# Attention weights by distance: one plain skewed load a pair and transposes on TensorE in place of two transposed loads

### What is the reference?

```python
# per sequence, 16 heads of d = 64; x is [2048, 1024]
q, k, v = split(layernorm(x) @ w_attn)
rel = tril(t - s)                                   # distance, 0 above the diagonal
att = q @ k.T / 8 + einsum('td,tsd->ts', q, embk[rel])
att = softmax(where(s <= t, att, -inf))
y = att @ v + einsum('ts,tsd->td', att, embv[rel])  # embv by distance
x = x + concat_heads(y) @ w_proj
x = x + max_prob * expert_mlp(layernorm(x))         # 1 of 8 experts a token, relu MLP, width 2048
```

### What was edited?

The store to `bm` is no longer skewed: a row holds its weights by key, behind 128 zeros, and only those zeros are written beforehand. The skew moves to the load: one plain transfer a pair reads each row one element further along, so that a column of `bt_sb` is a distance and queries stay on the partitions. TensorE then transposes it like `p_sb`, as one more group (`REL`) of the step eight back, behind the groups of the step two back; it is evicted to `pt_sb` through the same two PSUM buffers and three SBUF buffers, and the product with `evr_sb` is made in the place of a product with v.

```diff
--- before.py
+++ after.py
@@ -29,6 +29,7 @@
 NSLOT = 8
 R_AHEAD = 9
 Y_LAG = 8
+REL = 2
 NB = 15
 NA = 8
 XW = 1040
@@ -96,18 +97,18 @@
                 order.append(("r", n + R_AHEAD, c))
             if c == 0 and 0 <= n - 1 < NV:
                 order.append(("exp", n - 1, 0))
-            if c in groups:
-                order.append(("t", (n - 2, c), 0))
+
+            group = (n - 2, c) if c in groups else (n - Y_LAG, REL) if c == len(groups) and 0 <= n - Y_LAG < NV else None
+            if group:
+                order.append(("t", group, 0))
                 if pending:
                     order.append(("av", pending, 0))
-                pending = (n - 2, c)
-        if n == NV + 2:
+                pending = group
+        if n == NV + Y_LAG:
             order.append(("av", pending, 0))
-        w = n - Y_LAG
-        if 0 <= w < NV:
-            order.append(("yrel", w, 0))
-            if w % 8 == 7:
-                order.append(("ys", w // 16, w % 16 // 8))
+        w = n - Y_LAG - 1
+        if 0 <= w < NV and w % 8 == 7:
+            order.append(("ys", w // 16, w % 16 // 8))
         if n % 2 == 0:
             m = n // 2
             if m + 2 < NU:
@@ -241,7 +242,6 @@
         s_pw = [sem(f"s_pw{k}") for k in range(4)]
         s_bt = [sem(f"s_bt{k}") for k in range(3)]
         s_av = sem("s_av")
-        s_yr = sem("s_yr")
         s_ysd = sem("s_ysd")
         s_ys = sem("s_ys")
 
@@ -367,9 +367,13 @@
             o = v % 4 * T
             return p_sb[:, o + a:o + b]
 
-        def bt(v):
-            o = v % 6 * ND
-            return bt_sb[:, o:o + ND]
+        def group(key):
+
+            v, g = key
+            i = v // 16
+            if g == REL:
+                return bt_sb[:, v % 6 * ND:v % 6 * ND + distances(i)]
+            return pw(v, g * 1024, min((g + 1) * 1024, (i + 1) * 128))
 
         def sums(v):
 
@@ -474,8 +478,7 @@
                 sp.dma_start(out=rs[n * 128:(n + 1) * 128, 128 + ND:WR], in_=neg_sb[:]).then_inc(s_neg, 16)
                 sp.dma_start(out=rs[n * 128:(n + 1) * 128, 0:128], in_=zero_sb[:, 0:128]).then_inc(s_neg, 16)
             for n in range(NSLOT * 2):
-                sp.dma_start(out=bm[n * 128:(n + 1) * 128, :].rearrange("p (n c) -> p n c", n=2),
-                             in_=AP(zero_sb[:].tensor, 0, [[WR // 2, 128], [0, 2], [1, WR // 2]])).then_inc(s_zero, 16)
+                sp.dma_start(out=bm[n * 128:(n + 1) * 128, 0:128], in_=zero_sb[:, 0:128]).then_inc(s_zero, 16)
             sp.wait_ge(s_fill, 2)
             for b in range(2 * NB):
                 sp.dma_start(out=xs_w[b * 128:(b + 1) * 128, :], in_=fill_sb[:].bitcast(I32)).then_inc(s_xsz, 16)
@@ -511,19 +514,18 @@
                     if u == 0:
                         sp.wait_ge(s_zero, N_NEG)
                     if u >= NSLOT:
-                        sp.wait_ge(s_bt[(u - NSLOT) % 3], count(u - NSLOT, 3, 32))
-                    sp.dma_start(out=AP(bm.tensor, slot + WR - 1 - nn, dram_skew),
+                        sp.wait_ge(s_bt[(u - NSLOT) % 3], count(u - NSLOT, 3))
+                    sp.dma_start(out=AP(bm.tensor, slot + 128, [[WR, 128], [128 * WR, 2], [1, nn]]),
                                  in_=AP(p_sb[:].tensor, (u % 2) * 2 * T + lo, [[4 * T, 128], [T, 2], [1, nn]])
                                  ).then_inc(s_pw[u % 4], 16)
                 elif kind == "bt":
                     sp.wait_ge(s_pw[u % 4], count(u, 4))
                     if u >= 3:
-                        sp.wait_ge(s_yr, 2 * u - 4)
-                    for hh in range(2):
-                        row = ((u % NSLOT) * 2 + hh) * 128
-                        sp.dma_start(out=bt(2 * u + hh)[:, 0:nd].rearrange("p (k t) -> p k t", t=128),
-                                     in_=bm[row:row + 128, 128 + ND - nd:128 + ND], transpose=True
-                                     ).then_inc(s_bt[u % 3], 16)
+                        tbank_ready(sp, ("t", (2 * u - 5, REL)))
+
+                    sp.dma_start(out=AP(bt_sb[:].tensor, (u % 3) * 2 * ND, [[6 * ND, 128], [ND, 2], [1, nd]]),
+                                 in_=AP(bm.tensor, slot + 1 + nn - nd, [[WR + 1, 128], [128 * WR, 2], [1, nd]])
+                                 ).then_inc(s_bt[u % 3], 16)
                 elif kind == "xl":
                     if i >= 2:
                         sp.wait_ge(s_spill[i % 2], 16 * (i // 2))
@@ -645,8 +647,7 @@
         def copy_group(eng, copy, key):
 
             n = grp_no[key]
-            v, g = key
-            w = min(8, v // 16 + 1 - 8 * g) * 128
+            w = group(key).shape[1]
             k = tbank_ready(eng, ("t", key))
             if n >= 3:
                 eng.wait_ge(s_av, n - 2)
@@ -740,7 +741,7 @@
                     i = u
                     tot = sum_sb[:, (i % 2) * 16 + 8 * b:(i % 2) * 16 + 8 * b + 8]
                     inv = ysc_sb[:, b * 16:b * 16 + 8]
-                    dve.wait_ge(s_yr, 16 * i + 8 * b + 8)
+                    dve.wait_ge(s_av, grp_no[16 * i + 8 * b + 7, REL] + 1)
                     if i >= 1:
                         tbank_ready(dve, ("yt", i - 1))
                     dve.reciprocal(inv, tot).then_inc(s_ysd, 1)
@@ -911,8 +912,11 @@
                     pe.matmul(ps_s[k][:, 0:e - a], qT(u), kT(u, a, e), start=True, stop=True).then_inc(s_full[k], 1)
                 elif kind == "t":
                     v, g = u
-                    pe.wait_ge(s_exp, v + 1)
-                    transposes(("t", u), pw(v, g * 1024, (g + 1) * 1024), min(8, v // 16 + 1 - 8 * g))
+                    if g == REL:
+                        pe.wait_ge(s_bt[v // 2 % 3], count(v // 2, 3))
+                    else:
+                        pe.wait_ge(s_exp, v + 1)
+                    transposes(("t", u), group(u), group(u).shape[1] // 128)
                 elif kind == "av":
                     v, g = u
                     i, h = divmod(v, 16)
@@ -922,20 +926,16 @@
                     if opens and i >= 1:
                         pe.wait_ge(s_ys, 2 * (i - 1) + h // 8 + 1)
                     o = (grp_no[u] % 3) * 1024
-                    for j in range(min(8, i + 1 - 8 * g)):
-                        col = (8 * g + j) * C + h * 64
+                    nt = group(u).shape[1] // 128
+                    for j in range(nt):
+                        if g == REL:
+                            val = evr_sb[:, (8 - nt + j) * 64:(9 - nt + j) * 64]
+                        else:
+                            val = v_sb[:, (8 * g + j) * C + h * 64:(8 * g + j) * C + (h + 1) * 64]
                         ins = pe.matmul(ps_y[h // 8][:, (h % 8) * 64:(h % 8 + 1) * 64], pt_sb[:, o + j * 128:o + (j + 1) * 128],
-                                        v_sb[:, col:col + 64], start=(opens and j == 0), stop=False, skip_group_check=True)
+                                        val, start=(opens and j == 0), stop=(g == REL and h % 8 == 7 and j == nt - 1),
+                                        skip_group_check=True)
                     ins.then_inc(s_av, 1)
-                elif kind == "yrel":
-                    i, h = divmod(u, 16)
-                    nt = distances(i) // 128
-                    pe.wait_ge(s_bt[u // 2 % 3], count(u // 2, 3, 32))
-                    for j in range(nt):
-                        ins = pe.matmul(ps_y[h // 8][:, (h % 8) * 64:(h % 8 + 1) * 64], bt(u)[:, j * 128:(j + 1) * 128],
-                                        evr_sb[:, (8 - nt + j) * 64:(9 - nt + j) * 64], start=False,
-                                        stop=(h % 8 == 7 and j == nt - 1), skip_group_check=True)
-                    ins.then_inc(s_yr, 1)
                 elif kind == "yt":
                     pe.wait_ge(s_ys, 2 * u + 2)
                     transposes(("yt", u), y_sb[:], 8)
@@ -1070,7 +1070,7 @@
                         for m in range(4):
                             gp.wait_ge(s_pw[m], count(NU - 4 + m, 4))
                     if j == 3 and k == FP - 4:
-                        gp.wait_ge(s_yr, NV)
+                        gp.wait_ge(s_av, len(grp_no))
                     w = 16384 // FP
                     gp.dma_start(out=cols[:, k * w:(k + 1) * w], in_=w_in[e * 128:(e + 1) * 128, k * w:(k + 1) * w]
                                  ).then_inc(s_wf[k % 4], 16)
@@ -1078,7 +1078,7 @@
 
             bank_ready(gp, ("qk", NV - 1, len(key_chunks(NV - 1)) - 1))
             first_weights(0, 0)
-            gp.wait_ge(s_av, len(grp_no))
+            gp.wait_ge(s_av, grp_no[NV - 1, 1] + 1)
             first_weights(1, 0)
 
             gp.wait_ge(s_exp, NV)

```

### What did one profiled run look like?

The page is one execution under the profiler, slowest core; times in us unless marked ns, Lnnn a source line. Parts: engine busy times, 40 slices in busy tenths (PEclk is TensorE's granted clock), DMA queues, the critical chain, the costliest instruction groups (busy, mean ns, idle before and its releaser), DMA issues.

```text
span 2096.9 us, 36939 instructions; the slowest of 8 cores (1968.5 to 2096.9 us)
## 1 busy us (share of the span) xinstructions
PE 1450.9 (69%) x11533; PEld 859.5 (41%) x11533; DVE 733.7 (35%) x1913; ACT 817.5 (39%) x1506; POOL 262.0 (12%) x314
## 2 busy tenths in 40 slices
PE   1999556777766777777777788211729898947918
PEld 0444223444434444444444454101425655525514
DVE  3221233455545566566657666120001010100001
ACT  1333245556665566666656565100211212101201
POOL 5000000000000000000000000134303333332210
PEclk9999655566785677888768777555969999978969
DMA  9227446999999999999988996999992667998990
GB/s 192 60 60 264 75 120 181 216 216 246 263 248 251 244 242 253 241 263 232 218 201 208 197 209 157 133 163 161 113 122 64 118 116 141 163 188 153 229 193 21
DMA packets 413788, 374.12 MB, mean 178 GB/s; under 512 B 282287, under 2 KB 323407, under 8 KB 406434
## 3 DMA queue, kind: packets, MB, share of 16 engines
q1 hardware_dynamic: 373682, 265.60, 58.0%
q0 software_dynamic: 39920, 106.17, 29.0%
HBM read 358.84 MB, written 151.79 MB: 244 GB/s over the span
## 4 chain that ended last, share of the span: by engine, by line
PE 47%; DMA 19%; SPq 10%; issue 8%; another core or an unknown queue 4%; ACT 4%; DVE 4%; POOL 2%; ACTq 0%; DVEq 0%; POOLq 0%
PE ps_s L1017 10%; SPq L524 6%; PE ps_t L867 6%; PE ps_s L911 6%; PE ps_s L891 5%; DMA bm<-p_sb 5%; DMA w_sb<-w 5%; PE ps_y L995 4%; PE ps_t L995 4%; PE ps_s L950 3%; PE ps_y L927 3%; PE ps_s L886 3%; DVE s_sb L734 2%; DMA xb_sb<-xs 2%
## 5 line engine op out<-in xcount | busy, mean ns | idle before, releaser
L1017 PE MATMUL ps_s<-xb_sb,w_sb 128*128 128x256 bf16 x1920 | 238.8, 287 | 231.8 <-DMA xb_sb<-xs 80.1
L603 ACT CAST prv_sb<-ps_s 128x512 bf16<-128x512 f32 (+3 forms) x448 | 237.8, 538 | 357.3 <-PE ps_s L906 247.4
L614 ACT ACTIVATE p_sb<-s_sb,mx_sb 128x128 bf16<-128x128 f32 (+15 forms) x256 | 308.6, 1205 | 73.5 <-DMA bm<-p_sb 44.7
L642 ACT ACTIVATE hT_sb<-ps_s,b_sb 128x256 bf16<-128x256 f32 x240 | 99.3, 472 | 576.3 <-PE ps_s L1017 485.8
L734 DVE CUSTOM_DVE_ANT_0 s_sb<-ps_s,rel_sb,mx_sb 128x512 f32<-128x512 f32 (+3 forms) x384 | 249.2, 649 | 171.2 <-PE ps_s L911 150.0
L1017 PEld LDWEIGHTS ps_s<-xb_sb,w_sb 128*128 128x128 bf16 x1920 | 194.9, 103 | 275.1 <-issue 244.1
L867 PE MATMUL ps_t<-eye_sb,p_sb 128*128 128x128 bf16 x2176 | 245.0, 265 | 85.7 <-ACT p_sb L614 84.5
L911 PE MATMUL ps_s<-k_sb,q_sb 64*128 64x512 bf16 (+3 forms) x640 | 272.6, 442 | 40.1 <-DVE mx_sb L734 38.8
L867 PEld LDWEIGHTS ps_t<-eye_sb,p_sb 128*128 128x128 bf16 x2176 | 164.5, 117 | 211.9 <-issue 211.9
L927 PE MATMUL ps_y<-v_sb,pt_sb 128*128 128x64 bf16 x2176 | 159.5, 218 | 118.1 <-ACT pt_sb L653 92.1
L906 PE MATMUL ps_s<-ekr_sb,q_sb 64*128 64x512 bf16 (+3 forms) x448 | 205.7, 460 | 25.3 <-ACT prv_sb L603 23.9
(11 more groups left out here) (122 smaller groups left out, 1194.5 us busy)
## 6 DMA issues: line engine op xcount, KB each, us to landing
rs<-prv_sb SPq DMA_DIRECT2D x72, 512.0 KB, 5.8
rel_sb<-rs SPq DMA_DIRECT2D x64, 576.0 KB, 5.2
bm<-p_sb SPq DMA_DIRECT2D x64, 576.0 KB, 7.0
xt_sb<-x SPq DMA_DIRECT2D x32, 512.0 KB, 4.9
w_sb<-w POOLq DMA_DIRECT2D x64, 256.0 KB
x_spill<-xt_sb SPq DMA_DIRECT2D x16, 512.0 KB, 4.8
xs<-fill_sb SPq DMA_DIRECT2D x30, 260.0 KB, 4.7
wqkv_sb<-w_attn POOLq DMA_DIRECT2D x24, 256.0 KB, 19.6
```

What stands on the lines that cost most here:

```text
L603: act.copy(prv(u, a, e), ps_s[k][:, 0:e - a]).then_inc(s_free[k], 1)
L614: act.activation(pw(u, 0, n), s_sb[:, u % 2 * T:u % 2 * T + n], AF.Exp, bias=neg_max(u, last), scale=-1.0, accum_out=sums(u)).then_inc(s_e ...
L1017: ins = pe.matmul(ps_s[m // 2 % 4][:, m % 2 * 256:m % 2 * 256 + 256], w1(q, kk, kk + 1)[:, m * 128:(m + 1) * 128], xb(n)[:, kk * 256:(kk + ...
```

### What were the times without the change?

| what | value |
|---|---|
| time, median of 3 runs | 2100.69 us |
| the profiled execution's own time | 2098.48 us |
| its span on the slowest core | 2096.9 us |
| spans of the 8 cores | 1968.5 to 2096.9 us |
| TensorE busy | 1450.9 us (69%) |
| VectorE busy | 733.7 us (35%) |
| ScalarE busy | 817.5 us (39%) |
| SyncE's transfer queue, share of 16 engines' span | 58.0% |
| granted TensorE clock, mean | 0.780 |

### What was expected?

Transfer engines were taken to limit attention's first part before the change, TensorE both parts after it. Gains of 45 us in the first part and 20 in the second gave 2,101 - 65, about 2,035 us, range 1,965 to 2,100.

### What happened to the run time?

The kernel now needs 3.9% less time.

The changed kernel takes 2004.01 us (median of 4 runs) against 2110.65 us for the kernel before (median of 4). The prediction was 2,035 us. The ratios in this document leave out executions in which the cores of half the chip ran at a lower granted clock or the kernel took over 1.5% longer than its fastest execution. Taken so, the ratio is 0.9611, 95% interval 0.9551 to 0.967. The two medians themselves give 0.9495; the times kept do not show what makes the difference, so the gain is 4 to 5%.

What follows compares the result with a forecast made beforehand.

Steps and rivals of the forecast that it cites:

- The early part is limited by transfers and the issuing queue: Attention's first part, 230 to 650 us: transfer engines limit it; with transposes in TensorE's idle time it ends near 375, gaining 45.
- The store would cease to hold up the exponentials: Attention's second part: the store of the weights, made plain, no longer delays the exponentials, which lose 44.7 us to it.
- The later part gains only 20 us: Attention's second part: 1,024 transposes add 115 us, TensorE is busy 631 of 710 us, and it ends near 690.
- an aside for the low end: Both attention parts: denser TensorE may be granted more than 0.64 and 0.75 of its clock, giving the range's low end.
- TensorE becomes the limit and the added work lands whole, 115 us: Rival, second attention part: already TensorE-bound, it takes 115 us more against 45 won early; about 2,170 us; slower by over 2%: 0.11.

### Why was the prediction right in sign and range, and wrong in its parts?

Parts of attention are told for core 0 unless said otherwise: its first eight tiles took 411 us before and 376 after, the other eight 670 and 622. "In the mean" is over the eight cores of the same execution.

**Main cause.** The transfers by distance held attention back. With the loads made plain and the skew moved off the store, but no transpose added, attention shrinks from 1,081 to 1,000 us (349 + 651), and from 1,077 to 997 in the mean over the eight cores: 80 us, of which plain loads alone give 41 and the store without skew the rest. The 1,600 transposes that the change adds on top gain nothing: they cost 35 us in the first part and give 29 back in the second (eight cores; 27 and 28 on core 0), so that attention takes 1,003 us. That they cost no more goes with TensorE's clock, which is granted at 0.96 instead of 0.75 in the second part once they are there. The four largest groups of unchanged matmuls fall from 588.5 to 473.8 us there, summed by group, and the engine's whole busy time from 514 to 493 with the transposes in it. That is 21 us of the 28; over the eight cores it is half of the 29. The rest is less waiting, whose cause was not tried.

**The early part is limited by transfers and the issuing queue: right, a little too large.** The forecast was a gain of 45 us there, with the transposes of that part filling time in which TensorE was idle; measured were 35, in the mean 30. Plain loads alone gave 33, the store without skew another 28, the transposes took 27. That the queue's time counts was shown by giving it back: 1,392 tiny transfers in the changed kernel put 140 us of it back on the even cores and 184 on the odd ones, where the change had freed 169 to 180. The first part went to 401 and 417 us, against 409 before (means), with the transfer engines at 0.70 to 0.75 instead of 0.91. The end of the part, 375 us forecast and 376 measured, owes something to luck: the forecast was 341 us of TensorE's work and 35 of waits, and the trace shows 280 and 96. TensorE did not become the limit there.

**The store would cease to hold up the exponentials: right.** Their wait for it, 44.7 us before, is gone from the list of their releasers, and the store of 576 KB lands in 5.5 us instead of 7.0. That moving the skew from the store to the load would itself pay was not foreseen: with the loads already plain it was worth 2.5 points of the time.

**The later part gains only 20 us: the step that failed.** The prediction priced a transpose at 113 ns, 115 us for the second part, made TensorE 631 of 710 us busy and ended the part near 690, which leaves 59 us of waits that it did not derive. The clock was an aside for the low end. Measured was 493 us of TensorE and 130 of waits, 623 in all: the transposes took 81 us of busy time, 80 ns each, and the rest of TensorE's work shrank by more than that. The gain was 47 us, in the mean 44. Two errors of opposite sign, 138 us too much work and 71 too little waiting, kept the time within reach. The clock should have been a term of the sum: the rows showed TensorE about 73% busy and its clock at 0.75 of full, which is a mixture of its levels of 1.2 and 2.4 GHz. The store and the queue's time should have been terms of the second part too. Without any transpose it came down by 15 us in the mean, and tiny transfers on the queue of the changed kernel gave 26 of its 44 us back.

**TensorE becomes the limit and the added work lands whole, 115 us: refuted.** That was the strongest way to a slower kernel. With the old transfers and all the transposes, the second part took 670 us, as before, at a clock of 0.90. With the changed transfers and the product by distance merely repeated, once and twice over, the part took 643 and 648 us against 651 (the 648 on core 6), at 0.85 and 0.88. Work added to TensorE alone, for no use, cost no time. The Trainium skill, "TensorE: Matmul & The Clock Gate", section "What's actually happening", says that the throttled state is the default and that activity releases it; these runs agree, by the clocks just named.

**What stays open.** Without the transposes the whole kernel was faster: 1986.9 us against the change's 2005.0, means of the executions that enter the ratios 0.9415 and 0.9611 (the latter is not reproduced by the times listed for it, which give 0.950). In the mean over the cores it is 1,946 against 1,964 us. Attention accounts for 6 of these 18 us. The two were timed on different occasions, and the kernel before, on two occasions, differed by 12 us in its mean over the cores (2,077 and 2,065). The expert stage varies more than this between cores: from its first matmul to the end core 0 took 570 us before and 620 after, while the slowest core took 638 before and 598 after. No run was made on that stage, and no part of the gain is claimed from it. So it is not shown that the transposes pay for themselves in the kernel as a whole. They are what gives the product by distance its right operand; the faster run without them leaves that out.

### What carries over to other kernels?

Where a transfer queue and TensorE alternate as the limit, work moved from the queue to a TensorE that is about three quarters busy at a partly granted clock is cheaper than its price at that clock: forecast the unchanged matmuls at the clock they would be granted afterwards, as a term and not as a margin. Forecast waits as a term too: here they were 61 and 71 us larger than forecast in the two parts and hid how far off the busy time was. Take a change that has three parts (loads, store, transposes) apart before crediting it: here the loads and the store gave 80 us of attention, and the transposes cost 35 us in its first part and gave back 29 in its second. And when a layout needs a skew on one side of a round trip through DRAM, try both sides.

### What did the runs show of the hardware that was not expected?

- Useless matmuls can be free: some 2,010 more in a part of 650 us left its length at 648 us, with the granted clock up from 0.77 to 0.88 (core 6; 654 us without them).
- Issuing one transposed load took 1.09 us of the queue at least and 2.14 us in the median, a plain load of twice the data 0.36 at least and 0.68 in the median (core 0).
- Issuing a transfer of 32 bytes took 0.25 us in the median on the even cores and 0.34 on the odd ones.
- With a skew of one element per row moved from the store to the load, the store to DRAM landed in 4.9 instead of 6.6 us and the load, now skewed, in 6.4 instead of 7.4 (core 0). How much of it is the skew's alone is not shown: the same unskewed store landed in 6.6 us in the run with the tiny transfers.
